# Router of the first batch begun sooner, its choice of experts one operation at a time

**Trace summary.** How to read it: one execution, slowest core, us unless ns; L and a number is a source line. 1 busy time by engine, 2 the same in 40 slices (tenths; PEclk the granted TensorE clock), 3 DMA queues, 4 the chain that set the end, 5 groups by cost and what they waited for, 6 DMA issues and landing times.

```text
span 1405.9 us, 18718 instructions
## 1 busy us (share of the span) xinstructions
PE 1262.6 (90%) x5880; PEld 901.4 (64%) x5880; DVE 1083.5 (77%) x2304; ACT 877.1 (62%) x1399; POOL 412.5 (29%) x440
## 2 busy tenths in 40 slices
PE   3975768999999999999999999989997979989985
PEld 2434545666667666767756766656556868778874
DVE  4867768888988888888978887899755786557756
ACT  2645756767878667767797776657577634334431
POOL 0156421112211112201113211115631355853234
PEclk9988879999999999999999999999999989999998
DMA  5001036000000000000000002002212536645445
GB/s 203 8 1 60 1 120 239 9 5 5 9 4 9 4 5 5 8 5 5 8 4 9 23 12 86 16 5 79 83 53 95 172 117 192 203 136 153 146 136 162
DMA packets 64893, 91.22 MB, mean 65 GB/s; under 512 B 12703, under 2 KB 52704, under 8 KB 64544
## 3 DMA queue, kind: packets, MB, share of 16 engines
q1 hardware_dynamic: 45662, 55.27, 11.9%
q0 software_dynamic: 13920, 31.40, 8.1%
q10 hardware_dynamic: 5218, 3.39, 0.8%
HBM read 48.15 MB, written 41.80 MB: 64 GB/s over the span
## 4 chain that ended last, share of the span: by engine, by line
PE 65%; DVE 13%; ACT 8%; issue 6%; POOL 4%; DMA 2%; ACTq 1%; another core or an unknown queue 1%; POOLq 0%; DVEq 0%
PE PS L1982 10%; PE PS L1905 7%; PE PS L1908 6%; PE PS L1922 6%; PE PS L1925 6%; PE PS L1923 6%; PE PS L1857 6%; PE PS L2012 5%; DVE mx L1226 4%; DVE PL L1272 3%; PE PS L1843 2%; PE PS L1966 2%; POOL xbuf L1645 2%; PE PS L1995 1%; PE PS L1870 1%
## 5 line engine op out<-in xcount | busy, mean ns | idle before, releaser
L1226 DVE TENSOR_REDUCE mx<-PS 128x1 f32<-128x512 f32 x512 | 344.3, 684 | 48.3 <-PE PS L1857 47.2
L845 ACT ACTIVATE PT<-PS 128x1024 f32<-128x1024 f32 x256 | 262.3, 1025 | 188.6 <-PE PS L1908 182.5
L1272 DVE TENSOR_TENSOR PL<-PT,PH 128x512 fp32r<-128x512 f32 x512 | 358.7, 708 | 16.3 <-ACT PH L848 15.0
L848 ACT ACTIVATE PH<-PT 128x1024 fp32r<-128x1024 f32 x256 | 271.5, 1060 | 8.1
L1922 PE MATMUL PS<-PH,VH 128*65 128x512 f32 x512 | 213.2, 416 | 2.2 <-ACT OZ L859 2.0
L1925 PE MATMUL PS<-PL,VH 128*65 128x512 f32 x512 | 202.7, 396 | 0.0
L1923 PE MATMUL PS<-PH,VL 128*65 128x512 f32 x512 | 202.4, 395 | 0.0
L1857 PE MATMUL PS<-KA,Q 128*128 128x512 f32 x384 | 154.3, 411 | 13.5 <-DVE mx L1226 9.4
L1905 PE MATMUL PS<-Q,KA 128*128 128x512 f32 x384 | 129.8, 420 | 2.9 <-DMA Q<-mT 2.9
L1908 PE MATMUL PS<-Q,KB 65*128 65x512 f32 x384 | 122.0, 399 | 0.0
L950 ACT ACTIVATE sg<-PS 128x256 f32<-128x256 f32 x110 | 42.2, 383 | 103.0 <-PE PS L1982 86.5
(11 more groups left out here) (268 smaller groups left out, 2543.3 us busy)
## 6 DMA issues: line engine op xcount, KB each, us to landing
xbuf<-xT SPq DMA_DIRECT2D x26, 384.0 KB, 4.5
nxT<-in_wexp SPq DMA_DIRECT2D x9, 768.0 KB, 4.5
xg<-xbuf SPq DMA_DIRECT2D x52, 128.0 KB
ybuf<-nxT SPq DMA_DIRECT2D x44, 128.0 KB
ybuf<-yo SPq DMA_DIRECT2D x34, 128.0 KB
x<-in_x SPq DMA_DIRECT2D x8, 512.0 KB, 12.1
x_scratch<-x SPq DMA_DIRECT2D x2, 2048.0 KB, 7.3
nxT<-norm_scratch POOLq DMA_DIRECT2D x32, 128.0 KB
```

The costliest lines, as they stand in the source:

```text
L845: act.activation(PT[:, gs % 4, :], PS[:, bk:bk + 2, :].rearrange("p a n -> p (a n)"), ACT.Exp, scale=0.125).then_inc(sem("pt"), 1)
L848: act.activation(PH[:, gs % 4, :], PT[:, gs % 4, :], ACT.Copy).then_inc(sem("pt_h"), 1)
L1226: dve.tensor_reduce(mx[:, qb % 2, i, c:c + 1], PS[:, k, :], AX, ALU.max).then_inc(sem("dve_out"), 1)
L1272: dve.tensor_tensor(PL[:, gs % 4, cols], PT[:, gs % 4, cols], phf[:, gs % 4, cols], ALU.subtract).then_inc(sem("pl"), 1)
```

**Timings so far.**

| what | before |
|---|---|
| time, median of 3 runs | 1412.84 us (1410.04 to 1413.48) |
| the profiled execution: its own time / its span | 1408.02 us / 1405.9 us |
| PE busy in the span | 1262.6 us (90%) |
| DVE busy | 1083.5 us (77%) |
| ACT busy | 877.1 us (62%) |
| POOL busy | 412.5 us (29%) |
| chain that ended last, by engine | PE 65%, DVE 13%, ACT 8%, issue 6%, POOL 4% |
| first `choose` operation, last `place` operation of batch 0 | start at 899.5 us, at 939.7 us |

**Reference program.**

```python
h = _layernorm(x) * (1 + ca) + sa                       # x: 2 batches of 2048 tokens, 256 columns
x = x + ga * attention_over_channels(h)                  # small, in the front part of the kernel
h = _layernorm(x) * (1 + cb) + sb
# ffn_ref(h):
nx = rmsnorm(X, g1)
Q, Kc, Vc = nx @ Wq.T (4 heads of 64), nx @ Wkc.T, nx @ Wvc.T
attn = softmax(Q @ Kc.T * scale)                         # 2 batches x 4 heads, 2048 x 2048 each
X = X + (attn @ Vc) @ Wo.T
xf = rmsnorm(X, g2)
rw = softmax(xf @ Wr.T + expert_bias)                    # the router: 8 experts
topw, topi = top_k(rw, 2); topw = softmax(topw)
moe = swiglu(xf, shared) + sum over the 2 chosen experts of topw * swiglu(xf, expert)
x = x + gb * (X + moe)
```

**Modification.**

```diff
         rl = rlog_jobs(0)
         if bh == 5:
-            todo += spread(rl[:18], 30, 92)
+            todo += spread(rl[:18], 12, 84)
         if bh == 6:
-            todo += [(30, ("load_w", NE)), (30, ("load_w", 0))] + spread(rl[18:], 4, 50) + spread(route_jobs(0, 2), 54, 92)
+            todo += [(30, ("load_w", NE)), (30, ("load_w", 0))] + spread(rl[18:], 0, 36) + spread(route_jobs(0, 1), 38, 92)
```

**Effect.** The edit hardly moved the run time (-0.32%).

| | before | after |
|---|---|---|
| median (lowest to highest) of 12 runs each | 1412.91 us (1409.83 to 1416.01) | 1407.88 us (1404.62 to 1411.35) |
| ratio, with its 95% interval | | 0.9968 [0.9955, 0.9981] |
| the profiled execution: its own time / its span | 1408.02 / 1405.9 us | 1410.78 / 1408.8 us |
| PE busy, DVE busy | 1262.6, 1083.5 us | 1267.2, 1084.1 us |
| first `choose`, last `place` operation start at | 899.5, 939.7 us | 887.7, 941.0 us |

The change made the kernel faster by 0.32%, 4.5 us by the ratio (interval 2.7 to 6.4 us). The two profiled executions would say the contrary: the one before happens to be faster than all 12 runs of this table, the one after is among the slower.

What follows compares the result with a forecast made beforehand. TensorE was taken to bound the loop, with VectorE full while the chain runs. 4.5 us saved by thinning the chain, less 0.5 us for closer tiles, made 4 us less: 1408.8 us, range 1403.5 to 1414.5.

Steps and rivals of the forecast that it cites:

- VectorE's backlog in the chain costs TensorE time: Where the chain of choices runs: VectorE is full, 5.6 us of backlog arise over 38 places, close to TensorE's loss.
- half of the loss would remain, 4.5 us saved: Chain over 54 places: 2.7 us of backlog remain, about half; 4.5 us saved, all on TensorE's path.
- the whole loss that the forecast counted: TensorE around the chain: idle time of about 1 + 2.8 us and slower matmuls, 2 us; 5 to 7 us in all.
- The work of the chain: On VectorE: some 45 operations of about 0.28 us, 12.6 us, which the change thins but does not take away.
- single operations hold up the reductions less: In the chain: reductions are held less long, so part of the remaining loss vanishes, perhaps the clock's fall too; not sized separately.
- the closer tiles cost 0.5 us by waits for ScalarE's copies: Part by tiles, 30 jobs on 36 places instead of 46: TensorE already waited 0.8 us there; 0.5 us added.
- The way in which it could have ended slower: ScalarE waits for a buffer behind GpSimd's transfers, exponentials stop, TensorE's clock falls: near 1417 us; chance of slower 0.12.

**Why the forecast time was near, though two of its terms were not.**

The forecast was 1408.8 us, 4 us less than before: 4.5 us saved by a thinner chain, 0.5 us paid for tiles packed closer. Measured was a gain of 0.32%, 4.5 us. That the two agree is luck in good part: the saving was larger than forecast by about 5 us, the cost too, and the two errors cancelled.

**Main cause.** The change does two large things that partly cancel. Stretches of the loop were cut at the same steps in both kernels (32 steps and 96 places a head), and the numbers here are the means of two profiles each. In the stretch with the chain of choices (from place 42 of head 6 to place 18 of head 7) the loop takes 73.55 us instead of 82.94: 9.4 us saved. In the stretch ahead of it (places 18 to 42 of head 6) it takes 35.9 us instead of 30.0: 5.9 us lost, as TensorE waits there for a product that GpSimd now makes late. Two smaller parts repeat in both profiles: places 0 to 18 take 0.8 us more, the eight steps behind place 18 of head 7 take 1.1 us less. Together the loop gains 3.8 us from place 0 of head 6 on, inside the interval of the measured gain, 2.7 to 6.4 us.

**What the moved tile jobs have to do with it.** About 2 us of the 9.4 are tile jobs that left the stretch: with the tiles moved alone it took 80.9 us. Those jobs went to places 0 to 18, where 15 tile jobs now stand instead of 9. On places 18 to 42 there are 15 instead of 16, so the 5.9 us lost there are no moved work. They do come from the move of the tiles: with it alone this stretch took 34.5 us, and the kernel 1412.84 us, as long as before (ratio 1.0002).

**That VectorE's backlog in the chain costs TensorE time: held.** VectorE is full (11.8 to 12 of 12 us) in both kernels from 912 to 936 us, so its busy time does not tell them apart; TensorE's does: from 912 to 948 us it is busy 31.0 and 31.3 of 36 us before (two profiles), 34.2 and 33.9 after. In the kernel before, the chain of work that ended last runs between 897 and 943 us for 72% through two lines of VectorE, the reduction of the maxima and the rounding remainder. With more places but still pairs (places 38 to 92, tiles moved too) the stretch took 74.6 us and the kernel 0.27% less than before, so in this stretch room, with the moved tiles, gives most of the gain.

**That half of the loss would remain, 4.5 us saved: mis-sized.** The saving was 9.4 us in that stretch, some 7 us without the moved tiles, which is as much as the whole loss that the forecast counted (5 to 7 us). The work of the chain was sized well (12.6 us; its operations add up to some 13.5 us in the trace). The loss was not: it was read from two windows, up to 948 us, and as idle time and slower matmuls. The window ahead of them had another 1.1 us of idle time, and from 912 to 948 us TensorE ran 125 and 128 matmuls before and 145 and 149 after, a larger difference than its busy time shows.

**That single operations hold up the reductions less: shown in the time, not placed.** With single operations on the old places the kernel was 0.26% faster [0.9959, 0.9989], though its trace kept the waits where the chain ends (1.10, 1.18 and 0.70 us) and its stretch, 80.9 us, was only 2 us shorter. In the time, either half of the change by itself (room with the moved tiles 0.27%, single operations 0.26%) cannot be told from the whole (0.32%), so how the gain divides between room and single operations is open, to about 2 us in the stretch, as the same kernel's stretch differed by 1.8 to 2.9 us from one profile to the other.

**That the closer tiles cost 0.5 us by waits for ScalarE's copies: wrong in size and in kind.** Those waits (0.8 us in the kernel before) are gone. What grew was another wait of TensorE, for GpSimd's product of a finished head with its inverted softmax sums: 2.96 and 2.82 us (first and second profile) instead of 1.41 and 0.90, with the granted clock at 0.72 in that window and matmuls of 0.63 instead of 0.39 us behind it. It stood above the 0.8 us in the list of the kernel before from which the forecast took them, and was passed over:

```profile
PE PS L1870 <- POOL O L1623: 1.4, 1, 1.4
```

With the write of the inverted sums one place earlier in GpSimd's order, and nothing else, the wait was gone, the stretch took 29.2 us instead of 35.9, and the kernel took 1401.22 us, 0.86% less than before, where the whole change gave 0.32%. So the order of one job on an engine that was busy 29% of the span hid more than half of what the change and this move give together. The move was not tried in the kernel before; there the stretch took 30.0 us, so little of the 0.86% can be the old wait of that kernel.

**The way in which it could have ended slower was the right queue, read the wrong way round.** The forecast feared that ScalarE would wait for a buffer behind GpSimd's transfers. It was GpSimd that waited for ScalarE, 6.33 us ahead of a store, with a ready write behind it. The reciprocal was made at 847.30 us, the write was issued at 856.47. The Trainium skill, PSUM — Partial Sum Buffer, section "Engine vs sequencer instructions", says that the queues of ScalarE, VectorE and GpSimd are strictly first in, first out; the trace agrees, as the write went out only when the 0.54 us of the store before it had passed.

**Why a late write was so dear.** Issued at 856.47 us, 2.4 us behind the first of two loads of 768 KB of the experts' weights, it took 6.2 us to land; one place earlier it was issued at 851.79 us, ahead of those loads (856.45 us in that run), and took 1.7 us, which is also the median of the 30 writes of this kind. The Trainium skill, SBUF — State Buffer, section "Can I just issue two DMAs to hit both halves?", says that all of a kernel's DMAs land on the same 16 engines, whichever queue issues them; this fits the trace, where the write came from GpSimd's queue and the loads from SyncE's. The kernel before had part of this: its write, issued 0.4 us ahead of the loads, took 5.2 us, and TensorE waited 1.41 and 0.90 us (two profiles), behind which the clock stayed at 1.00. How much is the queue's and how much the loads' was not separated; moving the job cured both.

**What to carry to other kernels.**

When jobs are moved to another place of a list that several engines run in order, look at each engine's order for a ready job that has come to stand behind one that waits, above all on an engine that issues transfers and looks idle. Compare stretches cut at the same instruction in both traces: two effects of 9 and 6 us against each other showed as 4.5 us in the time, and as the wrong sign in the spans of two single executions. Where an engine is full before and after, read the gain from the engine that waits for it.

**What was not expected of the hardware.**

The price of a wait of TensorE did not grow evenly with its length. In the window around the projection, waits of 0.90, 1.19, 1.41 and 2.21 us (kernel before in its second profile, single operations on the old places, kernel before in its first profile, pairs on places 38 to 92) left the granted clock at 1.00, while waits of 2.82, 2.96 and 3.52 us (the change twice, tiles moved alone) went with a granted clock of 0.72, 0.72 and 0.86 in that window, so that the matmuls behind them ran at the lower of the two levels, 1.2 GHz, at first. The stretch of eight steps took 29.66, 30.00, 30.24 and 32.73 us with the first four, and 36.38, 35.39 and 34.53 us with the others.

The length of a wait does not decide it by itself. Where the chain ends, the changed kernel had the same two waits in both profiles, 0.91 us and then 0.69 or 0.70 us. In the first the granted clock fell to 0.88 in that window and matmuls behind them took 0.63 us; in the second it stayed at 1.00 and they took 0.39 us. The stretch with the chain took 74.98 us in the first and 72.12 us in the second.
